# A four-layer graph network on one core: biases added by one-row matmuls, a neighbour product put back into its rounds, and unrolled overflow blocks put into loops

## The chip, the cores and the metric

The program runs on one core of a Trainium2 chip. The metric is the device time of one execution in microseconds (us); the profile's span is the time from the first to the last instruction of the program on that core.

## The reference

Four graph layers over N = 3125 nodes with D = 64 features and E = 100000 edges (`src`, `dst`, sorted by `dst`), each behind a layer norm and a ReLU, each added to the residual `x`:

```python
h = relu(layernorm(x)); x = x + L0(h)     # attention, 4 heads, then gelu(cat(out, h) @ W1.T + b1) @ W2.T + b2
h = relu(layernorm(x)); x = x + L1(h)     # two mean-aggregations:
    nbr_r = segment_sum(edge_attr, dst) / deg
    for W, b in ((W1, b1), (W2, b2)):
        nbr_x = segment_sum(h[src], dst) / deg
        h = relu(cat(h, nbr_x, nbr_r) @ W + b)
h = relu(layernorm(x)); x = x + L2(h)     # mean over edges of cat(local, nbr - local) @ W.T + b, 0 without edges
h = relu(layernorm(x)); x = x + L3(h)     # attention, 8 heads, self loops, layer norm, relu(. @ W1 + b1) @ W2 + b2, layer norm
```

## The kernel before

Nodes lie in NC = 25 chunks of 128 partitions. The program sorts the edges, gathers rows for the first attention (POOL issues indirect DMAs, VectorE computes, 54 blocks), then runs three *rounds* `r = 0, 1, 2` of the aggregations of L1 (twice) and L2, then the second attention (27 blocks) and its feed-forward part. Engines have programs of their own and meet at semaphores; the order inside an engine is the order in the text.

Names: PE is TensorE's matmul, PEld its weight load; `P` = 128; `acc` (four banks), `pw`, `pt` (two banks each) are PSUM; all else is SBUF. `Hn` is the normed layer input, `X` the residual, `CAT` the concatenation (128 wide) that goes through a product, `T` and `NRT` hold transposes, `nbr_r` the mean of the edge attributes, `bias` five bias rows, here copied to all 128 partitions.

A **round** multiplies one-hot matrices (read back from `mt_dram`, 50 half-rows of *cells*, then OVB = 30 *overflow blocks* of BT = 16 tiles) with the rows `hsp` (three bf16 parts of `Hn`).

- Cells (`cells_mm` L2046, `take_chunk` L1659) run in `quads`: four units written out, a loop of four a turn (L386), the rest written out.
- Overflow blocks (`rest_mm` on TensorE, `add_group` on VectorE) are written out in full by `flat`. TensorE loads 16 chunk numbers from `jtab` (L2055) into registers, then issues 16 matmuls of 192 columns in four groups of four (L2062), each with a register computation for its address; each group waits for `cadd`, VectorE's count of additions, so that its bank is free. VectorE loads four chunk numbers from `itab` (L1664), and for each group waits for `cmm` and `cadd` and adds the bank to the chunk's sum (L1672). In the written-out form the values waited for are constants. The DMAs that fill the ring of four slots are issued by SP in a loop of their own (L677).
- Then VectorE reduces the three parts (L1675, L1676) and releases TensorE (`ev`), which transposes `CAT` (`transposes` L1864, ScalarE copies the banks in `transposed` L846) and runs `product` (L1874): for each of the 25 chunks one fp32 matmul of 64 columns with its own weight load, which the profile shows as two passes (x50). VectorE waits for `lin`, adds what is missing, applies the ReLU and writes `hsp` for the next round (L1644 to L1647). `CAT[:, :, 0:D] = Hn` (L1653) stands at the head of the round.

The part of the L1 products that depends on `nbr_r` alone is done before round 0: after the last carries of the first attention TensorE transposes `nbr_r` into `pw`, multiplies it with `W1b` for both layers, and VectorE writes product plus bias to `NBW[0]` (L1616) and `NBW[1]` (L1620), and adds the bias of L0 to `X` (L1618). POOL's 50 gathers of end rows (L815) run at that time. Inside the rounds VectorE adds `NBW[r]` or the bias of L2 to the product (L1681). The bias of the last feed-forward product is added to `Hn` before its product's result is waited for.

## Time and profile before

| | us |
|---|---|
| median of 3 runs (5728.99 to 5733.51) | 5732.22 |
| the profiled execution, its own time | 5732.22 |
| its span in the profile | 5730.4 |
| rounds 0, 1 and 2, each from its first matmul to that of the next stage (3680.9, 3878.8, 4091.0, 4297.6) | 198, 212, 207 |

In the rows below times are us from the start of the span, counts follow an x, "idle before" stands in square brackets with what ended it. `PEldq` and `DVEq` are the sequencers of TensorE and VectorE: register computations, table loads, waits and branches, whose durations are in ns. The granted clock is a share of TensorE's full clock: 1.00 is 2.4 GHz and 0.50 is 1.2 GHz; a stretch with both shows a mean.

### The profile page before, as it was taken

How to read it: one execution, taken by the hardware profiler on the slowest of the kernel's cores; microseconds unless marked ns; L12 is line 12 of the kernel's file. 1: busy time of each engine (PE TensorE's matmuls, PEld its weight loads, DVE VectorE, ACT ScalarE, POOL GpSimd, SP SyncE). 2: the span in 40 equal slices, each digit the busy share in tenths (PEclk: the TensorE clock that was granted, in tenths of full speed). 3: DMA queues.
4: the chain of work that ended last, by engine and by line, in shares of the span. 5: the costliest groups of instructions: out<-in, count | busy, mean ns of one | idle time of the engine just before them, and what ended most of it. 6: DMA issues, size and time to landing. Idle time of an engine off the chain costs nothing.

```text
span 5730.4 us, 52212 instructions
## 1 busy us (share of the span) xinstructions
PE 2499.7 (44%) x13082; PEld 1701.9 (30%) x13082; DVE 4013.5 (70%) x6987; ACT 1264.6 (22%) x4424; POOL 3581.8 (63%) x3760
## 2 busy tenths in 40 slices
PE   1795101102211233324333355467653676777745
PEld 0571100001211222323232245355541232323314
DVE  9778888887875777878778786233342667767656
ACT  0000000000000111111111111000002777777741
POOL 2777777777777777777777774200006777777730
PEclk6555555555555555555555555699886888888875
DMA  6212121212222233333333332356541232322220
GB/s 243 57 54 57 48 56 48 75 32 60 52 64 59 72 77 82 78 80 79 81 85 78 81 91 54 103 170 213 165 119 28 82 84 76 91 76 83 83 93 19
DMA packets 392355, 476.99 MB, mean 83 GB/s; under 512 B 216403, under 2 KB 252309, under 8 KB 384966
## 3 DMA queue, kind: packets, MB, share of 16 engines
q1 hardware_dynamic: 136550, 279.94, 14.9%
q0 software_dynamic: 114832, 133.36, 11.4%
q10 hardware_dynamic: 140752, 61.28, 3.8%
q8 instruction: 74, 1.21, 0.1%
q14 instruction: 147, 1.20, 0.1%
HBM read 295.04 MB, written 179.24 MB: 83 GB/s over the span
## 4 chain that ended last, share of the span: by engine, by line
POOL 51%; issue 21%; DVE 15%; DMA 6%; PE 6%; DVEq 0%; ACT 0%; POOLq 0%; SPq 0%; ACTq 0%
POOL arena L785 37%; POOL rec_dram L742 11%; DMA oh<-mt_dram 2%; DVE OHX L1480 2%; DVE arena L1672 2%; PE acc L2062 1%; DMA V<-in_edge_attr_dram 1%; PE acc L2046 1%; DMA rec_dram<-V,rowst 1%; POOL own_dram L762 1%; PE acc L2008 1%; POOL arena L815 1%; DVE oh L1490 1%; DVE arena L1506 1%; DVE arena L1502 1%
## 5 line engine op out<-in xcount | busy, mean ns | idle before, releaser
L785 POOL DMA_INDIRECT arena<-tab_dram,jst x2592 | 2518.6, 972 | 778.1 <-issue 775.9
L742 POOL DMA_INDIRECT rec_dram<-V,rowst x784 | 836.1, 1066 | 232.0 <-issue 223.3
L735 POOL TENSOR_TENSOR pdum<-pdum 128x1 f32<-128x1 f32 x197 | 53.1, 270 | 948.2 <-DVE arena L1700 695.9
L2000 PE MATMUL pw<-OHX 128*128 128x128 bf16 x1632 | 210.3, 310 | 795.8 <-DVE OHX L1480 795.8
L2008 PE MATMUL acc<-arena,oh 128*128 128x64 f32 x1952 | 419.6, 415 | 252.9 <-DVE oh L1490 252.9
L2008 PEld LDWEIGHTS acc<-arena,oh 128*128 128x128 f32 x1952 | 409.8, 325 | 267.3 <-issue 267.3
L953 ACT ACTIVATE arena<-arena,ew 128x64 f32<-128x64 f32 x1728 | 417.8, 333 | 31.2 <-PE acc L2081 31.2
L953 ACT ACTIVATE OHX<-arena,ew 128x64 f32<-128x64 f32 x1728 | 417.8, 333 | 2.5
L2081 PE MATMUL acc<-OHX,ident 128*128 128x512 f32 x432 | 251.5, 748 | 370.6 <-ACT OHX L953 370.6
L2000 PEld LDWEIGHTS pw<-OHX 128*128 128x128 bf16 x1632 | 156.5, 140 | 847.2 <-DVE OHX L1480 847.2
L1502 DVE TENSOR_TENSOR arena<-arena,pt 128x1024 f32<-128x1024 f32 x108 | 131.8, 1221 | 381.4 <-DMA arena<-tab_dram,jst 379.3
L905 ACT ACTIVATE arena<-dc 128x476 f32<-128x476 f32 x54 | 57.2, 1060 | 958.6 <-DVE dc L1471 958.6
L875 ACT COPY V<-arena 128x8 f32 (+1 forms) x98 | 20.1, 205 | 1124.2 <-DMA rec_dram<-V,rowst 1051.4
L1947 PE MATMUL acc<-ident,oh 128*128 128x128 f32 x224 | 55.1, 428 | 487.7 <-DVE vdum L1280 487.7
L2081 PEld LDWEIGHTS acc<-OHX,ident 128*128 128x128 f32 x432 | 102.7, 245 | 518.6 <-issue 507.8
L1480 DVE TENSOR_TENSOR OHX<-pt,OHX 128x2048 bf16<-128x2048 bf16 x204 | 249.5, 1223 | 5.9
L1268 DVE TENSOR_TENSOR oh<-oh 128x256 f32<-128x256 f32 x528 | 227.8, 431 | 25.0 <-DVE oh L1268 0.5
L1672 DVE TENSOR_TENSOR arena<-arena,acc 128x192 f32 x360 | 127.7, 355 | 167.3 <-PE acc L2062 123.3
L2062 PE MATMUL acc<-V,oh 128*128 x1440 | 198.1, 258 | 96.0 <-DVE arena L1672 89.7
L1103 DVE TENSOR_TENSOR OHX<-pt,arena 128x364 bf16<-128x364 bf16 x336 | 178.8, 532 | 64.2 <-PE pt L1923 18.0
L1530 DVE TENSOR_REDUCE pt<-V 128x272 f32<-128x1088 f32 x108 | 219.9, 2036 | 3.7
L2046 PE MATMUL acc<-V,oh 128*128 128x192 bf16 x1875 | 174.7, 251 | 92.6 <-DMA oh<-mt_dram 51.5
(537 smaller groups left out, 6050.0 us busy)
## 6 DMA issues: line engine op xcount, KB each, us to landing
oh<-mt_dram SPq DMA_DIRECT2D x90, 512.0 KB, 3.6
arena<-tab_dram,jst POOLq DMA_INDIRECT x2592
arena<-rec_dram SPq DMA_DIRECT2D x122, 288.0 KB, 3.5
mt_dram<-oh ACTq DMA_DIRECT2D x272, 128.0 KB, 1.7
oh<-mt_dram SPq DMA_DIRECT2D x75, 416.0 KB, 4.0
oh<-mt_dram SPq DMA_DIRECT2D x75, 384.0 KB, 4.0
rows_dram<-V SPq DMA_DIRECT2D x27, 1056.0 KB, 4.0
rows_dram<-arena SPq DMA_DIRECT2D x27, 1056.0 KB
```

The lines of the kernel that those rows point to most:

```text
L742: gp.indirect_dma_start(rec[:, :], bass.IndirectOffsetOnAxis(ap=rowst[:, q, k:k + 1], axis=0), recst[:, q, k, :], None).then_inc(S[f"scat{ ...
L785: gp.indirect_dma_start(hd.G[:, a.r, j, :], None, table[:, :], row_of(jst[:, a.r, j:j + 1])).then_inc(S[f"{x}g{a.r}"], 16)
L953: last = A.activation(V3r[vslot[f]][:, (k * H3 + h) * D:(k * H3 + h + 1) * D], G3[:, a.r, t, 0:D], ACT.Copy, scale=ew[:, a.q, t * H3 + h:t ...
L1268: V.tensor_tensor(o[r], a[r], b[r], op).then_inc(S["v"], 1)
L1480: V.tensor_tensor(paired(mones[c.slot].rearrange("p o t n -> p (o t) n")), iota_pairs(2 * GT, P), SD[:, bass.ds(c.u * (4 * GT), 4 * GT)].r ...
L1530: ins = V.tensor_reduce(part.rearrange("p (x f) -> p f x", f=RB), V0[:, :, 2 * k:2 * k + 2].rearrange("p (f k) h e -> p f (h e) k", k=RK), ...
L1672: V.tensor_tensor(o, o, group_sum(g), ALU.add).then_inc(S["cadd"], 1)
L2000: last = nc.tensor.matmul(unit_bank(c.slot)[:, k // 2 * P:(k // 2 + 1) * P], mones[c.slot][:, 0, k, :], mones[c.slot][:, 1, k, :], start=k ...
L2008: last = nc.tensor.matmul(o, roh[:, c.q, k, :], RG[:, c.r, k, 0:D], start=False, stop=True, skip_group_check=True)
L2046: last = nc.tensor.matmul(group_sum(a.t // 2), mring[:, a.t % 4, k, :], hsp[:, j * (3 * D):(j + 1) * (3 * D)], start=j == 0, stop=j == NC ...
L2062: last = nc.tensor.matmul(group_sum(g), mring[:, slot, g * 4 + k, :], hsp[:, bass.ds(rows[g * 4 + k] * (3 * D), 3 * D)], start=k == 0, sto ...
L2081: last = nc.tensor.matmul(row_bank(2 * f + k // RK), ident[:], V3r[vslot[f]][:, k * 512:(k + 1) * 512], start=k % RK == 0, stop=k % RK == ...
```

## The change

- `product` gets an optional bias: after a chunk's matmuls one more, with weights `ones[0:1, :]` (one partition, 128 columns) and `bias[:, bk, :]` (one partition, 64 columns). It is used in five products: L0's second, the three of the rounds, and the last. `bias` shrinks to one partition. VectorE's additions of biases go.
- The `nbr_r` part goes back into the rounds: round 0 transposes `nbr_r` after `CAT`; the products of rounds 0 and 1 have a second matmul per chunk with `NRT` and `W1b`. `NBW` goes.
- The copy `CAT[:, :, 0:D] = Hn` moves from the head of a round to behind its last addition.
- The overflow blocks go through `quads` instead of `flat`, on TensorE and on VectorE: blocks 0 to 3 and 28, 29 written out, blocks 4 to 27 in a loop of six turns, in each of the three rounds. Inside, the values waited for and the tables' addresses are computed in registers.

```diff
-        NBW = [OHXf[:, k * NC * D:(k + 1) * NC * D]...]
-        bias = sb("bias", [P, 5, D])
+        bias = sb("bias", [1, 5, D])
-                sp.dma_start(bias[:, k, :], t[name].unsqueeze(0).to_broadcast([P, D])).then_inc(S["wts"], 16)
+                sp.dma_start(bias[:, k, :], t[name].unsqueeze(0)).then_inc(S["wts"], 16)
...
 # ScalarE
-            exponentials("a", [CX0[1], CX0[2], FC0])
-            transposed(D, NRT, pw)
-            exponentials("a", [FX0], 3)
+            exponentials("a", [CX0[1], CX0[2], FC0, FX0])
             transposed(2 * D)
             ff_up(0, ACT.Gelu, D, b1c0)
             sqrt_()
             transposed(2 * D)
+            transposed(D, NRT)
...
 # VectorE, before round 0
-            v.wait_ge(S["lin"], 3)
-            V.tensor_tensor(NBW[0], acc_n, bias_of(1), ALU.add).then_inc(S["act"], 1)
-            v.wait_ge(S["act"], 3)
-            link(V.tensor_tensor(X[:], X[:], bias_of(0), ALU.add))
-            v.wait_ge(S["lin"], 4)
-            link(V.tensor_tensor(NBW[1], acc_n, bias_of(2), ALU.add))
...
 # VectorE, rounds
-                link(V.tensor_copy(CAT[:, :, 0:D], Hn[:]))
...
-                flat(OVB, add_group)
+                quads(v, OVB, add_group)
                 v.wait_ge(S["cadd"], (r + 1) * ADDS)
+                link(V.tensor_copy(CAT[:, :, 0:D], Hn[:]))
                 link(V.tensor_reduce(XC, SUM3...))
...
-                link(V.tensor_tensor(XC, acc_n, NBW[r] if r < 2 else bias_of(3), ALU.add))
                 if r == 0:
-                    link(V.tensor_scalar(Hn[:], XC, 0.0, None, ALU.max))
+                    link(V.tensor_scalar(Hn[:], acc_n, 0.0, None, ALU.max))
...
                 if r == 1:
-                    link(V.tensor_scalar(XC, XC, 0.0, None, ALU.max))
+                    link(V.tensor_scalar(XC, acc_n, 0.0, None, ALU.max))
                 else:
-                    link(V.tensor_tensor(XC, XC, hasin..., ALU.mult))
+                    link(V.tensor_tensor(XC, acc_n, hasin..., ALU.mult))
...
-            link(V.tensor_tensor(XC, Hn[:], bias_of(4), ALU.add))
-            v.wait_ge(S["lin"], 10)
-            link(V.tensor_tensor(Hn[:], XC, acc_n, ALU.add))
+            v.wait_ge(S["lin"], 8)
+            link(V.tensor_tensor(Hn[:], Hn[:], acc_n, ALU.add))
...
 # TensorE
+                    if bk is not None:
+                        last = nc.tensor.matmul(o, ones[0:1, :], bias[:, bk, :], start=False, stop=True)
...
-            transposes(nbr_r[:], D, pw)
-            for k in range(2):
-                if k:
-                    pe.wait_ge(S["act"], 3)
-                product([(NRT, D, W1b[:, k, :])], D)
...
-            product([(T2, D, WT[0:D, 3, :])], D)
+            product([(T2, D, WT[0:D, 3, :])], D, 0)
...
-                flat(OVB, rest_mm)
+                quads(pe, OVB, rest_mm)
                 pe.wait_ge(S["ev"], 4 + r)
                 transposes(CAT, 2 * D)
-                product([(T, 2 * D, W1a[:, r, :] if r < 2 else WT[:, 4, :])], D)
+                if r == 0:
+                    transposes(nbr_r[:], D)
+                if r < 2:
+                    product([(T, 2 * D, W1a[:, r, :]), (NRT, D, W1b[:, r, :])], D, 1 + r)
+                else:
+                    product([(T, 2 * D, WT[:, 4, :])], D, 3)
...
-            product([(T2, 2 * D, F2[:])], D)
+            product([(T2, 2 * D, F2[:])], D, 4)
```

## Rows read from the trace of the kernel before

**Rows 1.** the page: the span, and the chain that ended last.

```profile
span 5730.4 us, 52212 instructions
...
POOL 51%; issue 21%; DVE 15%; DMA 6%; PE 6%; DVEq 0%; ACT 0%; POOLq 0%; SPq 0%; ACTq 0%
```

**Rows 2.** windows: stretch, length, busy us per engine (PE, PEld, DVE, ACT, POOL), clock.

```profile
3565.70:3576.70 11.00, 10.92 (x50) 10.74 (x50) 1.82 (x1) 0.00 (x0) 8.56 (x9) 0.50 0.16 28
...
3640.80:3648.00 7.20, 6.23 (x16) 1.69 (x16) 0.00 (x0) 5.83 (x9) 0.00 (x0) 1.00 0.00 0
3648.07:3656.56 8.49, 8.48 (x50) 8.29 (x50) 0.00 (x0) 1.25 (x1) 0.00 (x0) 0.66 0.00 0
...
3856.28:3862.60 6.32, 5.85 (x25) 4.61 (x25) 0.00 (x0) 3.66 (x7) 0.00 (x0) 0.51 0.00 0
3862.68:3868.50 5.82, 5.79 (x50) 5.66 (x50) 0.00 (x0) 0.00 (x0) 0.00 (x0) 1.00 0.00 0
...
4055.40:4061.60 6.20, 5.66 (x25) 4.51 (x25) 0.00 (x0) 3.68 (x7) 0.00 (x0) 0.60 0.00 0
...
4268.00:4274.70 6.70, 4.87 (x25) 3.78 (x25) 1.03 (x2) 3.51 (x7) 0.00 (x0) 0.70 0.00 0
...
5695.40:5706.40 11.00, 10.93 (x50) 10.74 (x50) 0.00 (x0) 0.00 (x0) 0.00 (x0) 0.50 0.01 1
```

**Rows 3.** timeline, 3556 to 3635 us: start, us, engine, line, idle before.

```profile
3576.75 1.82 DVE L1620 TENSOR_TENSOR OHX<-acc,bias 128x1600 f32<-128x1600 f32 x1 [9.23 <-PE acc L1874]
...
3618.59 0.94 POOL L815 DMA_INDIRECT arena<-rows_dram,rend_u  x1 [0.30 <-issue]
3621.62 0.26 DVE L1623 TENSOR_TENSOR arena<-arena 128x100 f32<-128x100 f32 x1 [43.05 <-DMA arena<-rows_dram,rend_u]
```

**Rows 4.** timeline around the seam of rounds 0 and 1.

```profile
3868.51 1.82 DVE L1681 TENSOR_TENSOR arena<-acc,OHX 128x1600 f32<-128x1600 f32 x1 [12.28 <-PE acc L1874]
3870.37 0.99 DVE L1683 TENSOR_SCALAR Hn<-arena 128x1600 f32<-128x1600 f32 x1
...
3878.71 1.81 DVE L1653 COPY arena<-Hn 128x1600 f32<-128x1600 f32 x1
3878.84 7.09 PEld L2046 LDWEIGHTS acc<-V,oh 128*128 128x128 bf16 x63 [10.51 <-DVE V L1647]
```

**Rows 5.** timeline of two overflow blocks in round 0.

```profile
3764.84 2.02 PEld L2062 LDWEIGHTS acc<-V,oh 128*128 128x128 bf16 x16 [1.19 <-issue]
...
3766.19 0.35 DVE L1672 TENSOR_TENSOR arena<-arena,acc 128x192 f32 x1 [0.21 <-PE acc L2062]
...
3768.06 2.00 PEld L2062 LDWEIGHTS acc<-V,oh 128*128 128x128 bf16 x16 [1.19 <-issue]
```

**Rows 6.** sequencer instructions by source line: count, ns min/median/max.

```profile
L2055 PEldq TENSOR_LOAD <-jtab x90: 1101/1103/1117, 3750.5 to 4255.5; - x90
...
L1664 DVEq TENSOR_LOAD <-itab x90: 338/343/594, 3750.6 to 4256.1; - x90
...
L2062 PEldq FUSED_REGOPS  x1440: 46/46/51, 3751.7 to 4258.5; - x180
...
L386 PEldq COMPARE_BRANCH  x38: 76/208/223, 3692.0 to 5394.6; - x38
...
L371 PEldq EVENT_SEMAPHORE  x312: 51/51/8827, 1942.9 to 5512.6; - x156
L371 PEldq ALU_OP  x82: 32/32/36, 3888.3 to 5394.4; - x82
```

**Rows 7.** waits of DVE in the last attention (us in total, times, longest).

```profile
DVE arena L1453 <- issue: 13.0, 4, 3.4
```

**Rows 8.** weight loads by form: count, busy us, mean ns.

```profile
L1874 PEld LDWEIGHTS acc<-F,arena 128*128 128x128 f32 x50 | 10.7, 332 | 1.9 <-ACT arena L857 1.9
...
L1976 PEld LDWEIGHTS acc<-zrow 1*128 1x128 f32 x8 | 2.5, 326 | 3.5 <-issue 3.5
```

**Rows 9.** timeline at the start: TensorE waits for the weights.

```profile
31.68 0.71 PE L1851 MATMUL pt<-ident,OHX 64*64 64x64 f32 x5 [31.68 <-DMA b1c<-in_L_gnn_b_dram]
```

More of the change, by code:

```diff
@@ L256, in build @@
         NRT = OHXf[0:D, 0:2 * NC * D]
-        NBW = [OHXf[:, k * NC * D:(k + 1) * NC * D].rearrange("p (c d) -> p c d", d=D) for k in (2, 3)]
         SUM3 = area(0, 3)
@@ L477, in recs_to_load @@
             return [Recs(a.i, 2 * a.t + j) for j in range(2)]
-        def flat(n, body):
-            for t in range(n):
-                body(Group(t // 4, t % 4))
         def first_attention(eng, body):
@@ L839, in _, with transposed @@
             ntc, nln = [0], [0]
-            def transposed(K, dst=None, frm=pt):
+            def transposed(K, dst=None):
                 for b in range(-(-NC // 4)):
@@ L845, in transposed @@
                     bank = (ntc[0] % 2) * 512
-                    A.copy((T if dst is None else dst)[0:K, b * 512:b * 512 + m], frm[0:K, bank:bank + m]).then_inc(S["tc"], 1)
+                    A.copy((T if dst is None else dst)[0:K, b * 512:b * 512 + m], pt[0:K, bank:bank + m]).then_inc(S["tc"], 1)
                     ntc[0] += 1
@@ L889, in _, with exponentials @@
                 act.wait_ge(S[f"scat{q}"], SG * 16 * GT)
-            def exponentials(x, bufs, done=0):
+            def exponentials(x, bufs):
                 for k, buf in enumerate(bufs):
-                    act.wait_ge(S[x + "cx"], done + k + 1)
+                    act.wait_ge(S[x + "cx"], k + 1)
                     A.activation(buf, buf, ACT.Exp).then_inc(S[x + "cb"], 1)
@@ L1610, in _ @@
             V.tensor_copy(FM, Mn).then_inc(S["afd"], 1)
-            def bias_of(k):
-                return bias[:, k, :].unsqueeze(1).to_broadcast([P, NC, D])
-            v.wait_ge(S["lin"], 3)
-            V.tensor_tensor(NBW[0], acc_n, bias_of(1), ALU.add).then_inc(S["act"], 1)
-            v.wait_ge(S["act"], 3)
-            link(V.tensor_tensor(X[:], X[:], bias_of(0), ALU.add))
-            v.wait_ge(S["lin"], 4)
-            link(V.tensor_tensor(NBW[1], acc_n, bias_of(2), ALU.add))
             v.wait_ge(S["aeg"], 2 * NC * 16)
@@ L1639, in _ @@
             V.tensor_copy(CAT[:, :, D:2 * D], Hn[:]).then_inc(S["ev"], 1)
-            v.wait_ge(S["lin"], 5)
+            v.wait_ge(S["lin"], 3)
             link(V.tensor_tensor(X[:], X[:], acc_n, ALU.add))
@@ L1679, in _ @@
                 V.memset(vdum[:, 0:1], 0.0).then_inc(S["ev"], 1)
-                v.wait_ge(S["lin"], 6 + r)
-                link(V.tensor_tensor(XC, acc_n, NBW[r] if r < 2 else bias_of(3), ALU.add))
+                v.wait_ge(S["lin"], 4 + r)
                 if r == 0:
-                    link(V.tensor_scalar(Hn[:], XC, 0.0, None, ALU.max))
+                    link(V.tensor_scalar(Hn[:], acc_n, 0.0, None, ALU.max))
                     split_rows()
@@ L1686, in _ @@
                 if r == 1:
-                    link(V.tensor_scalar(XC, XC, 0.0, None, ALU.max))
+                    link(V.tensor_scalar(XC, acc_n, 0.0, None, ALU.max))
                 else:
-                    link(V.tensor_tensor(XC, XC, hasin[:].unsqueeze(2).to_broadcast([P, NC, D]), ALU.mult))
+                    link(V.tensor_tensor(XC, acc_n, hasin[:].unsqueeze(2).to_broadcast([P, NC, D]), ALU.mult))
                 link(V.tensor_tensor(X[:], X[:], XC, ALU.add))
@@ L1694, in _ @@
             V.memset(vdum[:, 0:1], 0.0).then_inc(S["ev"], 1)
-            v.wait_ge(S["lin"], 9)
+            v.wait_ge(S["lin"], 7)
             link(V.tensor_copy(AS[:], acc[:, 0:NC * 2 * H3].rearrange("p (c h) -> p c h", h=2 * H3)))
@@ L1855, in _, with transposes @@
             ntp, nln, nup = [0], [0], [0]
-            def transposes(src, K, into=pt):
+            def transposes(src, K):
                 for b in range(-(-NC // 4)):
@@ L1863, in transposes, with product @@
                     for j in range(min(4, NC - 4 * b)):
-                        last = nc.tensor.transpose(into[0:K, bank + j * P:bank + (j + 1) * P], src[:, 4 * b + j, :], ident[:])
+                        last = nc.tensor.transpose(pt[0:K, bank + j * P:bank + (j + 1) * P], src[:, 4 * b + j, :], ident[:])
                     last.then_inc(S["tp"], 1)
                     ntp[0] += 1
-            def product(parts, width):
+            def product(parts, width, bk=None):
                 pe.wait_ge(S["tc"], ntp[0])
@@ L1873, in product @@
                     for n, (TL, K, R) in enumerate(parts):
-                        last = nc.tensor.matmul(o, TL[0:K, c * P:(c + 1) * P], R, start=n == 0, stop=n == len(parts) - 1)
+                        last = nc.tensor.matmul(o, TL[0:K, c * P:(c + 1) * P], R, start=n == 0, stop=n == len(parts) - 1 and bk is None)
+                    if bk is not None:
+                        last = nc.tensor.matmul(o, ones[0:1, :], bias[:, bk, :], start=False, stop=True)
                 last.then_inc(S["lin"], 1)
```

## The prediction

> **What bounds the kernel now.** I read the page first: the span, and the chain that ended last. Half of that chain is POOL, which issues gathers for the two attentions [rows 1]. The change touches nothing there, so shares of the whole kernel say little; what counts is the stretch from 3540 to 4300 us, where POOL stops after its end rows, and the last product. So the second view is windows over that stretch: length, busy time and granted clock of each product and of the transposes before it [rows 2]. The third is the timeline at the places that are edited: the gap under POOL's gathers [rows 3], the seam between two rounds [rows 4] and the overflow blocks [rows 5]. The reader should see that in a seam the engines take turns: TensorE's product is one of the links, VectorE waits for it, so each pass added to a product is on the path. In the overflow blocks TensorE is the bound: it sits idle 1.19 us between blocks for "issue" and VectorE waits for it. The last views are the sequencers' instructions behind that idle time [rows 6], and a long loop in the last attention [rows 7].
>
> **What leaves the gap before round 0: nothing gained.** The `nbr_r` products and `NBW` end at 3576.75 + 1.82 = 3578.6 us, while VectorE waits for POOL's gathers, the last of them issued at 3618.59, until 3621.62 [rows 3]. Their cover is 43 us deep. Taking them away gives 0; a POOL issue that ran beside a VectorE addition may get back a microsecond at most, which I leave in the range. The addition of L0's bias to `X` goes from under the same cover, and that of the last product's bias from under TensorE's transposes.
>
> **Passes added to products.** Each product is 50 passes and takes 5.8 us at clock 1.00, 0.116 us a pass (at 3862.68 [rows 2]); at clock 0.50 it takes 10.9 us, 0.218 us a pass, with 64 rows of weights as with 128 (at 3565.70 and 5695.40 [rows 2]). The bias matmul loads one row of 128 columns. The nearest load of one row, at another place, took 326 ns beside 332 ns for a full one [rows 8], so I price a bias pass like any other. Its bounds are 0 and 0.218 us.
>
> Which clock holds? In L0 it stood at 1.00 for the 7.2 us ahead of the product, and the product's mean was 0.66: (0.66 - 0.50) / 0.50 x 8.49 = 2.7 us at 1.00, the rest at 0.50, though TensorE was busy throughout. So there it was granted for 9.9 us, and the work that followed did not keep it. I take 10 us for each product of the rounds too, from the rise, which the mean of the transposes' stretch places:
> - L0: 50 passes more, all behind the fall: 50 x 0.218 = +10.9.
> - Round 0: the rise comes at the end of `CAT`'s transposes (0.51 over 6.32 us [rows 2]). Then the transposes of `nbr_r`, +6.3 by the same row. 3.6 us are left at 1.00, 31 passes; 119 of 150 at 0.218 are 25.9. 29.5 - 5.8 = +23.7.
> - Round 1: 0.60 over 6.2 us, so 1.2 us of the ten are used; 8.8 us, 76 passes, then 74 x 0.218 = 16.1: 24.9 - 5.8 = +19.1.
> - Round 2: 0.70 over 6.7 us uses 2.7; 7.3 us, 63 passes, then 37 x 0.218 = 8.1: 15.4 - 5.8 = +9.6.
> - The last product, at 0.50 throughout: +10.9.
>
> Together +74.2, and 6.3 for the transposes. Lower bound for passes: clock 1.00 in L0 and the rounds, 5.8 + 11.6 + 11.6 + 5.8, and 10.9 at the end, +45.7. Upper bound: 0.50 for all passes of the rounds, 10.9 + 26.9 + 26.9 + 16.0 + 10.9 = +91.6.
>
> **VectorE in the seams.** The copy to `CAT` took 1.81 us at the head of round 1 while TensorE had begun at 3878.84 [rows 4]: it was hidden, because VectorE has nothing to do until the first unit is done. Behind the last addition VectorE is the only engine that works, and TensorE waits for it: 3 x (1.81 + 0.04) = +5.6. What goes: in rounds 0 and 1 an addition of 1.82 and a maximum of 0.99 from SBUF become one maximum that reads `acc`. The addition that reads `acc` takes 1.82 [rows 4]; no maximum from there is shown, its bounds are 0.99 and 1.82, and I take 1.82: -1.0 each. In round 2 one addition of 1.82 goes. Together -3.9.
>
> **The loops.** In the written-out form a block takes 3.22 us (3764.84 to 3768.06 [rows 5]): 16 matmuls with a register computation each, 2.02 us or 0.126 us a piece, and 1.19 us idle, of which the table load is 1.10 [rows 6]. All of it is the sequencer's time, so anything it is given in addition counts. In the loop it must also compute the table's address, the value for the slot's wait and four values for `cadd`: 6 instructions. The shortest such instruction lasts 32 ns, the computation in a matmul's address 46 [rows 6], and 0.126 us is the whole pace with weights and matmul, so each costs between 0.03 and 0.126. VectorE's gap between additions, 0.21 us [rows 5], holds two sequencer instructions; by that I take 0.10: 0.6 us a block. At a turn's end come an addition, the branch (208 ns) and a new start, some 0.4 us by the same pace, 0.1 a block. So +0.7 us for each of 3 x 24 blocks: +50.4. From below: three computations at 0.05 and 0.07 for the turn, 0.22, +16. From above: a wait of its own (51 ns) and a computation for each value of `cadd`, 0.21 for each of four, and 0.3: 1.14, +82. VectorE gets eight such values a block, but computes them while its addition of 0.35 us runs; it takes 4 x 0.56 + 0.34 = 2.6 us a block, under TensorE's 3.9. Queued behind TensorE's waits is only its own next group. SP's loads have until then more time, not less.
>
> **The start.** `bias` loads one partition instead of 128. TensorE waits until 31.68 us for all weights [rows 9], while VectorE's counting, of which the later matmuls have need, goes on behind it; 0.
>
> **Sum**, against the profiled execution's own time, 5732.2, which is also the median: 74.2 + 6.3 + 5.6 - 3.9 + 50.4 = +132.6, 5864.8 us.
>
> **Rivals.**
> 1. *The bias passes are almost free*, since one row of 64 columns is little work. 250 passes at some 0.2 less: -47 or so, 5818. Against it stand rows 8: the load is the pass, and it goes by columns.
> 2. *The sequencer's extra work is hidden* and the loops cost nothing: 5814. For it would speak a queue that is full; the 1.19 us of idle array before each block says that it is empty.
> 3. *The loops stall at their branch.* In the last attention VectorE's loop, whose turn is some 500 instructions long, sat idle for "issue" 13.0 us in 4 turns, at most 3.4 [rows 7]. Five taken branches in each of three rounds at 3.4 us are +51: 5916. Against it: the new turn is five times shorter, and the branches on TensorE took at most 223 ns without such gaps. The Trainium skill (Runtime: NRT & Kernel Launch, Instruction fetch mechanics) says that a taken branch whose target isn't in the two pages held of the instructions must wait for a fetch; by that rule a turn that fits would go without, one that straddles pages badly would not. Rows 7 agree with it for the long loop.
> 4. *Not slower*: written-out code is what TensorE waits for, and its table load of 1.10 us is in truth slow because instructions are fetched at the same time; the loop would shorten it. Place: the 1.19 us before each block. The rest of the change costs 82.2, so the looped blocks would have to shrink by 1.14 us each. Were the load to fall to VectorE's 0.34 [rows 6], that gives 72 x 0.76 = 55, 5759, still slower; all of the 1.19 gives 5729. Against it: 1.10 us for 16 registers and 0.34 for 4 is the same cost per register, and 1101 to 1117 ns is no spread of a fetch.
>
> **How the numbers follow.** Forecast 0.74, rival 1 0.09, rival 2 0.05, rival 3 0.08, rival 4 0.04 (of it 0.02 below, 0.01 within 0.2%). Low end: 45.7 + 6.3 + 1.7 + 16 = +70, 5802; it also holds rivals 1 and 2. High end: 91.6 + 6.3 + 1.7 + 82 = +182, 5914; it holds half of rival 3. Range 5800 to 5915. 0.2%, 11.5 us, is about what a measurement of this kernel can tell from no change. Slower 0.96, same 0.02, faster 0.02.
>
> **What would show it.** TensorE's product in round 0 at x150, 25 to 33 us long, with a mean clock near 0.6; L0's and the last one at x100 and 11 us longer; an L1653-like copy ahead of the reduction in each round; a pitch of 3.9 us between table loads inside the loops and 3.2 outside; the gap before round 0 still ending at 3621 to 3622. A pitch of 3.3, a bias pass well under 0.1 us, or a clock that stays at 1.00 through the long products would bring the time down to the low end; idle "issue" of 3 us at branches would bring it up.

## The result, and the profile after

The changed kernel took 5926.8 us (median of 4 runs, 5918.0 to 5931.2) against 5732.5 us for the kernel before (4 runs, 5729.0 to 5733.5). The ratio is 1.0338, with a 95% interval from 1.0320 to 1.0356: 3.4% slower. The forecast was 5865, with a range up to 5915. The sign was right; of the loss of 194 us, 133 had been foreseen.

The page of the kernel after, the span and the chain that ended last. TensorE's share of the chain has gone from 6% to 11%, and the product's two lines are now in it by name, L1854 (the product's own matmul) and L1856 (the bias matmul). L2039 is the matmul of the overflow blocks.

```profile
span 5923.7 us, 53534 instructions
...
POOL 50%; issue 20%; DVE 13%; PE 11%; DMA 5%; ACT 0%; POOLq 0%; DVEq 0%; SPq 0%; ACTq 0%
POOL arena L779 35%; POOL rec_dram L736 11%; PE acc L2039 4%; DMA oh<-mt_dram 2%; DVE OHX L1473 2%; PE acc L1854 2%; PE acc L1856 1%; PE acc L2023 1%; POOL own_dram L756 1%; DMA V<-in_edge_attr_dram 1%; DMA rec_dram<-V,rowst 1%; PE acc L1990 1%; DVE oh L1483 1%; DVE arena L1495 1%; DVE V L1515 1%
```

Windows over the five products of the kernel after (L0, the three rounds, the last), and over the transposes of round 0. They answer to [rows 2].

```profile
3647.25:3676.58 29.33, 29.32 (x100) 23.62 (x100) 0.00 (x0) 1.25 (x1) 0.00 (x0) 0.53 0.00 0
3892.30:3903.10 10.80, 9.43 (x50) 6.97 (x50) 0.00 (x0) 7.04 (x14) 0.00 (x0) 0.72 0.00 0
3903.10:3947.82 44.72, 44.71 (x150) 36.11 (x150) 0.00 (x0) 0.00 (x0) 0.00 (x0) 0.52 0.00 0
4156.54:4201.86 45.32, 45.31 (x150) 36.57 (x150) 0.00 (x0) 0.00 (x0) 0.00 (x0) 0.51 0.00 1
4425.53:4455.07 29.54, 29.53 (x100) 23.83 (x100) 0.00 (x0) 0.00 (x0) 0.00 (x0) 0.53 0.00 1
5868.80:5899.70 30.90, 30.90 (x100) 24.95 (x100) 0.00 (x0) 0.00 (x0) 0.00 (x0) 0.50 0.00 0
```

The numbers of passes are the expected ones, x100 and x150. Their time is not: 100 passes at a clock of 0.50 took 30.9 us, where 50 had taken 10.93 [rows 2]. And the weight loads (PEld) are busy for less than the matmuls' time, 24.95 of 30.90 us, though nothing is waited for. Before, the two were nearly equal (10.74 and 10.93).

The timeline of TensorE's weight loads in L0's product. Each row is one matmul with its two passes.

```profile
3659.34 0.50 PEld L1854 LDWEIGHTS acc<-WT,arena 64*128 64x128 f32 x2
3659.95 0.49 PEld L1856 LDWEIGHTS acc<-bias,ones 1*128 1x128 f32 x2
3660.57 0.50 PEld L1854 LDWEIGHTS acc<-WT,arena 64*128 64x128 f32 x2
3661.18 0.49 PEld L1856 LDWEIGHTS acc<-bias,ones 1*128 1x128 f32 x2
```

The loads last 0.50 us, then 0.11 us pass without one, and the next matmul starts at a pace of 0.61 us. Before, a matmul of two passes took 0.44 us at this clock (10.93 / 25, [rows 2]) and its loads followed one another. So a matmul takes 0.17 to 0.18 us more: 0.11 is the pause, and the rest lies in the pair of loads itself, busy for 0.50 us where it had been 0.43 (10.74 / 25). The pause stands ahead of every matmul, and at every one the number of weight rows changes: 64, 1, 64, 1. The same form by form, for round 0's product: the idle time before each of the three forms is 2.8 us (3.3 for the first, which also waited for ScalarE), 25 times 0.11. A single load is as long with one row as with 128.

```profile
L1854 PEld LDWEIGHTS acc<-W1a,arena 128*128 128x128 f32 x50 | 12.1, 300 | 3.3 <-ACT OHX L840 0.5
L1854 PEld LDWEIGHTS acc<-W1b,OHX 64*128 64x128 f32 x50 | 12.1, 300 | 2.8
L1856 PEld LDWEIGHTS acc<-bias,ones 1*128 1x128 f32 x50 | 11.9, 295 | 2.8
```

VectorE in the seam behind round 0, and the end of the gap ahead of round 0, in the timeline of the kernel after; they answer to [rows 3, 4].

```profile
3620.81 0.26 DVE L1606 TENSOR_TENSOR arena<-arena 128x100 f32<-128x100 f32 x1 [69.45 <-DMA arena<-rows_dram,rend_u]
...
3882.80 1.82 DVE L1656 COPY arena<-Hn 128x1600 f32<-128x1600 f32 x1
3884.65 5.65 DVE L1657 TENSOR_REDUCE arena<-arena 128x1600 f32<-128x4800 f32 x1
...
3947.85 1.82 DVE L1664 TENSOR_SCALAR Hn<-acc 128x1600 f32<-128x1600 f32 x1 [55.57 <-PE acc L1856]
```

The copy stands on the path, 1.85 us a round. The maximum that reads `acc` takes 1.82, as assumed. The gap ends at 3620.81 instead of 3621.62.

TensorE's table load by source line, first the kernel before, then the kernel after, each for round 0: 30 loads whose first and last start 94.0 us apart, and 109.0 us.

```profile
L2055 PEldq TENSOR_LOAD <-jtab x30: 1101/1103/1117, 3750.5 to 3844.5; - x30
```

```profile
L2032 PEldq TENSOR_LOAD <-jtab x30: 1102/1107/1117, 3769.4 to 3878.4; - x30
```

Rounds 1 and 2 show 109.0 as well. So the 193.3 us between the two spans can be laid out whole:

| part | predicted | measured | from |
|---|---|---|---|
| five products | +74.2 | +143.0 | 179.8 - 36.8, windows and [rows 2] |
| 72 looped blocks | +50.4 | +45.0 | 3 x 15.0 |
| transposes of `nbr_r` in round 0 | +6.3 | +4.4 | 10.8 - 6.4 |
| copy to `CAT` | +5.6 | +5.6 | 3 x 1.85 |
| VectorE behind the products | -3.9 | -3.9 | 1.82 each |
| gap before round 0 | 0 | -0.8 | 3620.81 - 3621.62 |
| sum | +132.6 | +193.3 | |

Between each two neighbouring products too, these parts agree with the two traces to within 1 us. Almost all of the miss is the first row of this table.

### The profile page after: what moved, and what is told of

It reads as the page before. It is cut to its first block, busy times and chain, and to the rows that moved or that the text cites. A ratio compares the mean times of both kernels' runs of the same rounds, so it can differ in the third digit from the quotient of the medians.

```text
span 5923.7 us, 53534 instructions
## 1 busy us (share of the span) xinstructions
PE 2662.1 (45%) x13332; PEld 1808.8 (31%) x13333; DVE 4000.1 (68%) x6981; ACT 1264.8 (21%) x4424; POOL 3582.9 (60%) x3760
## 4 chain that ended last, share of the span: by engine, by line
POOL 50%; issue 20%; DVE 13%; PE 11%; DMA 5%; ACT 0%; POOLq 0%; DVEq 0%; SPq 0%; ACTq 0%
POOL arena L779 35%; POOL rec_dram L736 11%; PE acc L2039 4%; DMA oh<-mt_dram 2%; DVE OHX L1473 2%; PE acc L1854 2%; PE acc L1856 1%; PE acc L2023 1%; POOL own_dram L756 1%; DMA V<-in_edge_attr_dram 1%; DMA rec_dram<-V,rowst 1%; PE acc L1990 1%; DVE oh L1483 1%; DVE arena L1495 1%; DVE V L1515 1%
## 5 line engine op out<-in xcount | busy, mean ns | idle before, releaser
L2039 PE MATMUL acc<-V,oh 128*128 x1440 | 233.5, 320 | 107.0 <-DVE arena L1653 92.4
```

Source lines behind the costliest of these rows:

```text
L2039: last = nc.tensor.matmul(group_sum(g), mring[:, slot, g * 4 + k, :], hsp[:, bass.ds(rows[g * 4 + k] * (3 * D), 3 * D)], start=k == 0, sto ...
```

## The experiments

Three causes could make the pause. Theory A: the number of weight rows changes. Theory B: a pass must wait when it accumulates onto the columns that the matmul just before it wrote. Theory C: a one-row matmul is slow by itself. The loops had their own question, what in them costs 0.63 us a block. Each time below is a median; the ratio is to the kernel before on the same chip.

**Loops written out again (e1).** On the changed kernel:

```
-                quads(v, OVB, add_group)
+                flat(OVB, add_group)
-                quads(pe, OVB, rest_mm)
+                flat(OVB, rest_mm)
```

> The changed kernel with the overflow blocks written out again on both engines; all else stays. Theory of the prediction (a looped block costs TensorE's sequencer more register work, and nothing more): 72 blocks x 0.63 us, the +15.0 us a round that the two traces show, come back, 5926.8 - 45 = 5882, and the products stay as long as they are in the changed kernel (r0 44.7 us). Rival (the loops also spoil the clock of the products behind them): the products of the rounds get shorter as well, by up to half of what they lost, 5850 or less. Rival (the blocks are slower because of the clock, which falls to 0.50 in the loops, and it would fall anyway): less than 20 us come back.

Measured: 5882.5 us, ratio 1.0255 (1.0238 to 1.0272), 44.3 us less than the changed kernel. The 30 table loads of round 0 take 94.0 us again, the products stay at 29.5, 45.2, 45.5, 29.6 and 30.9 us. So the loops cost 45 us and do nothing to the products behind them.

**Biases back on VectorE (e2).** On the changed kernel, the one-row matmuls go; `nbr_r`'s part stays in the products:

```
-                    if bk is not None:
-                        last = nc.tensor.matmul(o, ones[0:1, :], bias[:, bk, :], start=False, stop=True)
...
+                link(V.tensor_tensor(XC, acc_n, bias_of(1 + r), ALU.add))
```

> The changed kernel with the biases added on VectorE again and all one-row matmuls gone (250 passes fewer); the product of nbr_r stays in rounds 0 and 1, as do the loops. The passes that are left in L0, round 2 and the last product should stream at their old pace (8.5, 5.8 to 11 and 10.9 us). Theory A (a pass is slow when the number of weight rows differs from that of the matmul before it): rounds 0 and 1, with 128 and 64 rows in turn, keep 0.30 us a pass at clock 0.50, about 29 us each; products together 84 instead of 180 us, 5927 - 96 + 4 for VectorE = 5835. Theory B (a pass is slow when it accumulates onto the columns that the matmul just before it wrote): the same, 5835. Theory C (only the one-row matmul is slow): rounds 0 and 1 stream, 20 to 21 us each, 5927 - 113 + 4 = 5818.

Measured: 5841.1 us, 1.0187 (1.0170 to 1.0204). The products of rounds 0 and 1, where rows of 128 and 64 alternate without any one-row matmul:

```profile
3882.70:3912.76 30.06, 30.05 (x100) 24.26 (x100) 0.00 (x0) 0.00 (x0) 0.00 (x0) 0.52 0.00 0
4123.81:4152.97 29.16, 29.16 (x100) 23.53 (x100) 0.00 (x0) 0.00 (x0) 0.00 (x0) 0.54 0.00 0
4378.03:4383.83 5.80, 5.79 (x50) 5.66 (x50) 0.00 (x0) 0.00 (x0) 0.00 (x0) 1.00 0.00 0
```

100 passes with 128 and 64 rows in turn take as long as 100 with 64 and 1. Theory C falls; round 2, with one form again, is back at 5.8.

**Same number of rows (e3).** On the changed kernel, the same count of passes, but no change of rows in any product:

```
-                        last = nc.tensor.matmul(o, ones[0:1, :], bias[:, bk, :], start=False, stop=True)
+                        last = nc.tensor.matmul(o, row0[0:parts[0][1], :], bias[0:parts[0][1], bk, :], start=False, stop=True)
...
-                    product([(T, 2 * D, W1a[:, r, :]), (NRT, D, W1b[:, r, :])], D, 1 + r)
+                    product([(T, 2 * D, W1a[:, r, :]), (NRTF, 2 * D, W1b[:, r, :])], D, 1 + r)
```

> The changed kernel with the same number of passes, but each bias matmul has as many rows as the product's own matmul ahead of it (a matrix whose first row is ones and the rest zeros, against the bias in all partitions), and the weights of the nbr_r part are padded with zero rows from 64 to 128. So the number of rows never changes within a product; the accumulation onto the same columns stays. Theory A (change of row number): every pass streams at 0.218 us at clock 0.50 and 0.116 at 1.00; products 20 + 30 + 30 + 18 + 22 = 120 instead of 180 us, 5867. Theory B (same columns): no change, 5920 to 5932. Theory C (the one-row matmul itself): as A.

Measured: 5833.1 us, 1.0174 (1.0157 to 1.0191), 94 us less than the changed kernel with not one pass less. Windows over the products of the rounds and the last one:

```profile
3884.88:3901.85 16.97, 16.96 (x150) 16.82 (x150) 0.00 (x0) 0.00 (x0) 0.00 (x0) 1.00 0.00 1
4112.27:4129.24 16.97, 16.96 (x150) 16.82 (x150) 0.00 (x0) 0.00 (x0) 0.00 (x0) 1.00 0.01 2
4354.84:4366.22 11.38, 11.38 (x100) 11.24 (x100) 0.00 (x0) 0.00 (x0) 0.00 (x0) 1.00 0.01 1
...
5777.54:5799.14 21.60, 21.59 (x100) 21.41 (x100) 0.00 (x0) 0.00 (x0) 0.00 (x0) 0.50 0.00 1
```

Loads and matmuls are again busy side by side (16.82 and 16.96). At a clock of 0.50, 100 passes take 21.6 us instead of 30.9: the change of rows cost 0.093 us a pass. Theory B falls with this run, since all the accumulation is still there. The gain is larger than the 60 us expected, because the expectation reckoned with a clock that falls in mid-product, and it stood at 1.00 through all three products of the rounds.

**Another bank (e4).** On the changed kernel; it leaves the biases out of the result:

```
-                        last = nc.tensor.matmul(o, TL[0:K, c * P:(c + 1) * P], R, start=n == 0, stop=n == len(parts) - 1 and bk is None)
+                        last = nc.tensor.matmul(o, TL[0:K, c * P:(c + 1) * P], R, start=n == 0, stop=n == len(parts) - 1)
-                        last = nc.tensor.matmul(o, ones[0:1, :], bias[:, bk, :], start=False, stop=True)
+                        last = nc.tensor.matmul(pt[:, 0:D], ones[0:1, :], bias[:, bk, :], start=True, stop=True)
```

> The changed kernel with each one-row bias matmul writing to a PSUM bank of its own, apart from the product's, as a group by itself: the same instructions in the same order with the same rows, but nothing accumulates onto the bias matmul's neighbour. It leaves the biases out of the result. Theory A (change of row number): no change, 5920 to 5932. Theory B (same columns): L0, round 2 and the last product stream, 100 passes x 0.218 = 20 to 22 us each instead of 29 to 31, and of rounds 0 and 1 the pairs between W1a and W1b stay slow: products about 138 instead of 180 us, 5885. Theory C: no change.

Measured: 5929.2 us, 1.0336 (1.0319 to 1.0353); the products take 29.4, 45.5, 44.3, 29.3 and 30.9 us, as in the changed kernel. Theory B is out from the other side too: L0's, round 2's and the last product no longer accumulate onto a neighbour's columns at all, and none of them is shorter by more than 0.3 us.

**Which numbers of rows count as the same? (e6, e11)** On the kernel of e3, only row numbers differ:

```
+            BR = (33, 128, 65, 96, 65)
...
-                        last = nc.tensor.matmul(o, row0[0:parts[0][1], :], bias[0:parts[0][1], bk, :], start=False, stop=True)
+                        last = nc.tensor.matmul(o, row0[0:BR[bk], :], bias[0:BR[bk], bk, :], start=False, stop=True)
```

> The kernel of e3_same_rows (bias matmul with a first row of ones), but with row numbers that differ: L0's product 64 with a bias matmul of 33 rows; round 0 128, 65 (nbr_r), 128; round 1 128, 96 (nbr_r), 65; round 2 128 with 100; the last product 128 with 65. Theory A1 (any change of the number of rows stops the overlap): the products are as long as in the changed kernel, 29, 45, 45, 29, 31 us, and the time is 5927, save round 0's step from bias to W1a, both of 128 rows. Theory A2 (what matters is a class of rows, up to 64 or up to 128, that the numbers fall in): every pass streams, 18, 17, 17, 11 and 22 us as in e3_same_rows, and the time is 5833. If only some of the five are fast, their row numbers tell where the classes end.

Measured: 5850.0 us, 1.0212 (1.0195 to 1.0229), 17 us over e3. The windows over L0, rounds 0 and 1 and the last product:

```profile
3646.76:3664.00 17.24, 17.24 (x100) 17.05 (x100) 0.00 (x0) 1.25 (x1) 0.00 (x0) 0.64 0.00 0
3892.85:3909.81 16.96, 16.96 (x150) 16.82 (x150) 0.00 (x0) 0.00 (x0) 0.00 (x0) 1.00 0.00 1
4119.75:4149.43 29.68, 29.68 (x150) 29.49 (x150) 0.00 (x0) 0.00 (x0) 0.00 (x0) 0.55 0.00 1
...
5799.40:5821.00 21.60, 21.59 (x100) 21.41 (x100) 0.00 (x0) 0.00 (x0) 0.00 (x0) 0.50 0.00 1
```

64 with 33, and 128 with 65 and with 96: all stream, with the loads busy all of the time (round 2, 128 with 96 rows and not with 100 as its expectation has it, took 11.38 us at 1.00 too). Round 1 is 12.7 us longer than in e3, and that only because the clock was 0.55 there; it is most of the 17 us between the two kernels.

The other side of the edges, the kernel with `BR = (32, 128, 96, 64, 32)` and `nbr_r`'s part at 128 rows:

> The kernel of e3_same_rows with other row numbers for the bias matmul, one look at the passes: L0 64 with 32; round 0 128, 128, 128; round 1 128, 128, 96; round 2 128 with 64; the last product 128 with 32. Theory A2 (the row numbers fall in classes whose upper ends are 32, 64 and 128; 33 with 64, 65 with 128 and 100 with 128 streamed in e6_row_classes): L0, round 2 and the last product are slow, a pause before each change and 0.29 to 0.31 us a pass, 29, 29 and 31 us; rounds 0 and 1 stream, 17 to 32 us. Rival (only a single row is apart, all others up to 64 belong together): L0 streams, 18 us.

Measured: one run, 5890.0 us. L0 (64 with 32), round 1 (128, 128, 96), round 2 (128 with 64), the last (128 with 32):

```profile
3650.27:3677.88 27.61, 27.60 (x100) 22.26 (x100) 0.00 (x0) 1.25 (x1) 0.00 (x0) 0.58 0.00 0
...
4133.72:4163.91 30.19, 30.19 (x150) 30.00 (x150) 0.00 (x0) 0.00 (x0) 0.00 (x0) 0.54 0.00 1
4388.84:4417.49 28.65, 28.65 (x100) 23.12 (x100) 0.00 (x0) 0.00 (x0) 0.00 (x0) 0.56 0.00 1
...
5833.30:5864.21 30.91, 30.90 (x100) 24.95 (x100) 0.00 (x0) 0.00 (x0) 0.00 (x0) 0.50 0.00 0
```

32 beside 64 pauses where 33 beside 64 did not, and 64 beside 128 pauses where 65 did not. Here the busy time of PEld tells the two apart at a glance: 30.00 of 30.19 us in round 1, which streams at a low clock, and 23.12 of 28.65 in round 2, which pauses. So 33 to 64 rows are one class as far as tried and 65 to 128 another, with edges between 32 and 33 and between 64 and 65. Whether all numbers up to 32 are one class was not tried: 1 and 32 rows each stood beside 64 or 128, not beside each other.

**Parts apart (e7).** On the changed kernel, the bias first in four wide matmuls, then all 25 chunks of one part, then all of the next:

```
+                if bk is not None:
+                    for b in range(0, NC, 8):
+                        m = min(8, NC - b)
+                        nc.tensor.matmul(acc[:, b * D:(b + m) * D].rearrange("p (c d) -> p c d", d=D), ones[0:1, :],
+                                         bias[:, bk, :].unsqueeze(1).to_broadcast([1, m, D]), start=True, stop=True, skip_group_check=True)
+                for n, (TL, K, R) in enumerate(parts):
+                    for c in range(NC):
...
```

> The changed kernel with each product in another order: first the bias into all columns, as four one-row matmuls of up to 512 columns; then W1a's part of all 25 chunks, then W1b's part of all 25. The arithmetic is the same, the number of rows changes twice or three times in a product instead of at every matmul. Theory A (change of rows): the 50 or 100 passes stream at 0.112 us at clock 1.00, the eight wide passes cost 0.2 to 0.45 us each: about 11, 15, 15, 9 and 14 us instead of 29, 45, 45, 29, 31, together 116 us less, 5811. Theory B (accumulation): W1b's part accumulates onto columns written 25 matmuls before, so it would stream as well, so this run tells nothing on B; it tells whether the change can be had without its cost. Theory C (one-row matmul slow in itself): 4 instead of 25 of them, so L0, round 2 and the last as by A, but rounds 0 and 1 too: no difference.

Measured: 5844.7 us, 1.0193 (1.0176 to 1.0210), 82 us less than the changed kernel; expected were 116. The products take 14.9, 26.6, 24.8, 13.9 and 16.7 us, 97 in all. The theory holds (a change of rows once or twice in a product instead of at each matmul), and two terms of the estimate don't: the eight wide passes took 4.07 us in L0, and the clock in the rounds was 0.52 to 0.61, not 1.00.

**Which engine's loop? (e8, e9)** Two kernels, each the kernel before with one engine's overflow blocks in a loop:

```
-                flat(OVB, rest_mm)
+                quads(pe, OVB, rest_mm)
```

> The kernel before with the overflow blocks of TensorE alone in a loop; VectorE's are still written out. Theory of the prediction (the cost of the loops is register work of TensorE's sequencer): all of it, +45 us, 5778. Rival (VectorE's loop, which must compute eight values a block for its waits, holds TensorE up): under +20 us here, and the rest in e9_loop_vector.

```
-                flat(OVB, add_group)
+                quads(v, OVB, add_group)
```

> The kernel before with the overflow blocks of VectorE alone in a loop; TensorE's are still written out. Theory of the prediction: VectorE needs some 2.6 us for a looped block, TensorE 3.2 for a written-out one, so nothing shows: 5733 within 8 us. Rival (VectorE's register work is in the path, since each addition frees the bank for the next group): +10 us or more, with idle issue on VectorE between additions.

Measured: TensorE's alone 5783.2 us, 1.0083 (1.0063 to 1.0102); VectorE's alone 5736.9 us, 1.0006 (0.9996 to 1.0015), no difference. The table loads of a round span 109.0 us in the first and 94.0 in the second. All of it is TensorE's. What its sequencer was given in addition, by source line in the first of the two:

```profile
L2060 PEldq ALU_OP  x216: 32/32/36, 3766.9 to 4303.3; - x108
L2060 PEldq FUSED_REGOPS  x72: 42/42/42, 3766.2 to 4301.5; - x72
...
L2055 PEldq FUSED_REGOPS  x72: 60/60/60, 3765.0 to 4300.2; - x72
```

For each of 72 blocks these are 3 + 1 + 1 instructions, and one more for the slot's wait: six, as counted. They last 32 to 60 ns, and each moves what follows by some 0.09 us: where one stands in front of a group's first matmul, the gap between the weight loads is 0.08 to 0.13 us in place of 0.03. The table load is as long in the loop as outside, 1107 and 1103 ns.

**One wait a block (e12).** Is it the count of instructions? The kernel of e8 with one value computed for `cadd` in place of four:

```
-                        pe.wait_ge(S["cadd"], r * ADDS + NC + (max(done - 3, 0) if isinstance(done, int) else done - 3))
+                        if g == 0:
+                            pe.wait_ge(S["cadd"], r * ADDS + NC + done)
```

> The kernel of e8_loop_tensor (the kernel before with TensorE's overflow blocks in a loop), but TensorE waits once a block for the additions, ahead of its first group, for all additions of the block before. So a looped block computes one value for that wait instead of four. Theory of the prediction (every instruction given to TensorE's sequencer costs about 0.1 us): 3 of 6 go, 72 x 0.27 = 20 us less than e8_loop_tensor, 5763. Rival (the loop is slower because the clock falls to 0.50 in it, or because of its branches): within 5 us of e8_loop_tensor, 5783. The stricter wait itself should cost nothing, since the last addition ends while the table is loaded.

Measured: 5764.3 us, 1.0048 (1.0032 to 1.0063), 19 us under e8. The 30 loads take 102.7 us, 6.3 us less than in e8, 0.26 a looped block for three instructions:

```profile
L2055 PEldq TENSOR_LOAD <-jtab x30: 1102/1106/1117, 3753.8 to 3856.5; - x30
```

The clock was no part of it, though over the overflow blocks of round 0 it was 1.00 in the kernel before, 0.70 in e8 and 0.68 here. Within this trace a turn of four looped blocks took 14.33 us where the clock stood at 1.00 throughout (3810.61 to 3824.94) and 14.31 where it stood at 0.50 throughout (4033.76 to 4048.07): where the sequencer sets the pace, a slower array is hidden by it.

**The copy alone (e10).** On the kernel before:

```
             for r in range(3):
-                link(V.tensor_copy(CAT[:, :, 0:D], Hn[:]))
...
                 v.wait_ge(S["cadd"], (r + 1) * ADDS)
+                link(V.tensor_copy(CAT[:, :, 0:D], Hn[:]))
```

> The kernel before with one edit: the copy of Hn into CAT is made behind the last overflow addition instead of at the head of each round. Theory of the prediction (at the head it is hidden, behind the last addition it is on the path): 3 x 1.87 = +5.6 us, 5739. Rival (it delays nothing, or frees the head of the round by as much): 5733. The difference is near what the measurement can tell; in the trace the seam from the last addition to the reduction must show the copy, 1.8 us, ahead of L1675's reduction.

Measured: 5746.4 us, 1.0018 (1.0009 to 1.0027), 5 to 15 us slower; its trace has the copy ahead of the reduction, 1.82 us at 3849.45. Slower as expected, in a size that agrees with 5.6 us at the low end of the interval.

**The idea without its costs (e13, e14).** On the kernel before: `nbr_r`'s part goes into PSUM ahead of the wait for VectorE, the bias is the 65th row of its weights.

```
+                pe.wait_ge(S["cadd"], (r + 1) * ADDS)
+                if r < 2:
+                    for c in range(NC):
+                        nc.tensor.matmul(acc[:, c * D:(c + 1) * D], NRT1[:, c * P:(c + 1) * P], W1b[:, r, :], start=True, stop=True, skip_group_check=True)
...
                 pe.wait_ge(S["ev"], 4 + r)
                 transposes(CAT, 2 * D)
```

> The change's idea without its costs, on the kernel before: loops written out, the copy at the head. The nbr_r part is computed into PSUM in rounds 0 and 1 too, but ahead of the wait for VectorE, while VectorE reduces the sums (7.5 us, against 50 passes x 0.112 = 5.6 at clock 1.00), from nbr_r transposed once in the gap under POOL's gathers; the bias of rounds 0 and 1 is row 65 of that part's weights against a row of ones, so it costs no pass; round 2's is written by eight wide one-row passes in the same place; L0's and the last one stay on VectorE. The product then accumulates 50 passes of 128 rows in one run. Expected by the theory of row classes (65 rows stream like 128, nothing alternates): one VectorE pass of 1.0 us less in rounds 0 and 1 and 1.8 in round 2, 5733 - 4 = 5729. Rival (the extra passes use up the time at clock 1.00, so that the product behind them runs at 0.50): +5 us in each of three seams, 5744.

Measured: 5741.6 us, 1.0005 (0.9996 to 1.0014), no difference. This form begins a new sum at every chunk, and the `nbr_r` part and the bias of most chunks are missing from its result. The next one begins a sum once a bank, `start=c % 8 == 0`, and has them:

> The kernel of e13_folded with one flag mended: e13_folded began the sum anew at every chunk of the early part, by which PSUM dropped what was written to the same bank before, so that the nbr_r part and the bias of most chunks were missing from its result; this one begins once a bank. Same instructions in the same order, so the same time as e13_folded, 5736 to 5746, no difference from the kernel before that can be told. Rival (VectorE's 3.8 us less show after all): 5729.

Measured: 5740.2 us, 1.0009 (1.0000 to 1.0018). No version of the change beats the kernel before. Round 0's early part and its product:

```profile
3851.43:3860.02 8.59, 8.59 (x51) 8.59 (x52) 7.52 (x3) 0.00 (x0) 0.00 (x0) 0.65 0.16 46
3865.78:3871.58 5.80, 5.79 (x50) 5.66 (x50) 0.00 (x0) 0.00 (x0) 0.00 (x0) 1.00 0.00 0
```

In round 0 VectorE was ready at 3858.98 and the early part ended at 3860.02. In round 1 it took 9.70 us and ended 2.1 us behind VectorE. In the trace of e13 it ended 2.4 and 2.3 us behind. So 3.1 to 4.7 us are lost, about as much as the 3.8 that VectorE saved. The rival, that the extra passes use up the time at clock 1.00, is not shown: the product of round 1 did take 8.56 us at a clock of 0.65 in e14, but all three took 5.8 in e13, and one of the three took 8.4 to 8.8 us in each of e8, e9 and e10 as well, which have no early part.

**The biases alone, with and without the change of rows (e15, e16).** Two kernels on the kernel before that differ only in the rows of the bias matmul. The first:

```
+                    if bk is not None:
+                        last = nc.tensor.matmul(o, ones[0:1, :], bias[0:1, bk, :], start=False, stop=True)
```

> The kernel before with one part of the change alone: the five biases by one-row matmuls, 50 passes more in each of five products; nbr_r, the loops and the copy stay as before. Theory A (row classes): each product of 100 passes as long as in the changed kernel, L0 +20.8, three rounds +23.7 each, the last +20.0, less 1.8 for VectorE's addition in round 2: +110, 5846. The prediction's pricing (a bias pass like any other, 10 us at clock 1.00): +10.9, +7, +8, +10, +10.9, less 1.8: +45, 5781.

and the second:

```
+                    if bk is not None:
+                        last = nc.tensor.matmul(o, row0[0:parts[0][1], :], bias[0:parts[0][1], bk, :], start=False, stop=True)
```

> The kernel of e15_bias_one_row with the bias matmuls at 64 or 128 rows, as many as the product's own. Same passes, same places. Theory A: 18, 11.4 in each round at clock 1.00, 21.6: +9.5 + 3 x 5.6 + 10.7 - 1.8 = +35, 5771. If the clock falls in a product of the rounds, that one costs up to 10 us more. The difference to e15_bias_one_row, 75 us by this, is the price of the row classes with what they do to the clock; within it, the part of the clock is read from the granted clock of each product.

Measured: 5843.8 us, 1.0190 (1.0174 to 1.0206), and 5768.1 us, 1.0055 (1.0039 to 1.0070): +110 and +34, expected +110 and +35; the prediction's pricing of a pass would have made the first +45. The traced execution of the second was the slowest of its four, 5778.3 us of 5761.5 to 5778.3, so its windows show more than its median does. The products of the first, L0 to last:

```profile
3646.55:3674.51 27.96, 27.96 (x100) 22.57 (x100) 0.00 (x0) 1.25 (x1) 0.00 (x0) 0.57 0.00 0
3881.63:3911.79 30.16, 30.16 (x100) 24.34 (x100) 0.00 (x0) 0.00 (x0) 0.00 (x0) 0.52 0.00 1
4106.11:4135.74 29.63, 29.63 (x100) 23.94 (x100) 0.00 (x0) 0.00 (x0) 0.00 (x0) 0.53 0.00 1
4343.89:4372.74 28.85, 28.85 (x100) 23.29 (x100) 0.00 (x0) 0.00 (x0) 0.00 (x0) 0.55 0.00 1
...
5787.68:5818.59 30.91, 30.90 (x100) 24.95 (x100) 0.00 (x0) 0.00 (x0) 0.00 (x0) 0.50 0.00 1
```

and of the second:

```profile
3647.08:3665.23 18.15, 18.15 (x100) 17.97 (x100) 0.00 (x0) 1.25 (x1) 0.00 (x0) 0.60 0.00 0
3873.01:3884.39 11.38, 11.38 (x100) 11.24 (x100) 0.00 (x0) 0.00 (x0) 0.00 (x0) 1.00 0.00 1
4078.71:4090.09 11.38, 11.38 (x100) 11.24 (x100) 0.00 (x0) 0.00 (x0) 0.00 (x0) 1.00 0.01 1
4300.47:4319.95 19.48, 19.48 (x100) 19.29 (x100) 0.00 (x0) 0.00 (x0) 0.00 (x0) 0.56 0.00 1
...
5731.91:5752.54 20.63, 20.62 (x100) 20.44 (x100) 0.00 (x0) 0.00 (x0) 0.00 (x0) 0.53 0.00 1
```

Together 147.5 and 81.0 us for the same 500 passes. Of the 66.5 us between them, the change of rows is about 500 x 0.093 = 46.5, by its price at clock 0.50, and the other 20 go with the lower clock of the first.

## Why the prediction missed, step by step

- **The bound and the place.** Right: TensorE's product is a link of each seam, and whatever was added to it came out in the span.
- **The gap before round 0.** Right: nothing gained from the work under POOL's gathers but 0.8 us.
- **The price of a pass.** Wrong, and this is the miss. The step was "I price a bias pass like any other. Its bounds are 0 and 0.218 us", and the same price was given to the passes of `nbr_r`. It rested on [rows 8]: a load of one row lasts as long as a full one. That is so in the kernel after as well, 295 ns beside 300. But the duration of a load isn't the pace of a stream. [rows 2] had the pace only for products of a single form, and in the new products the form changes at each matmul. A pass cost 0.31 us at clock 0.50 (30.90 / 100) where 0.218 was the upper bound. The old passes became dearer too, since the pause stands ahead of them as well. With no change of class, e16, a pass costs what the prediction said.
- **The size of that.** 600 passes x 0.093 = 56 us, by the price at clock 0.50, at which most of them ran. The rest of the 69 us is the next step.
- **The clock in the products.** Wrong in size and in form. "I take 10 us for each product of the rounds" gave 2.7 + 3.6 + 8.8 + 7.3 = 22.4 us at 1.00. In the kernel after, the clock fell at 3649.25, 3905.25, 4157.84 and 4427.49, after 2.00 + 2.15 + 1.30 + 1.96 = 7.4 us in the four products, and stood at 0.50 for the rest of each. 15.0 us less at 1.00, in which by the prediction's own prices 1.88 times as many passes fit, are 13 us. With the 56 that is 69, as much as was missed. Nor is ten microseconds a constant of streaming products: in e3 the clock stood at 1.00 through 17 us in two of them, in e6 it was 0.55 on the mean in one just like them. From one product of 8.5 us [rows 2] that could not be told.
- **Transposes, copy, maximum.** Copy and maximum right: +5.6 for +5.6, and 1.82 us. The transposes of `nbr_r` were priced too high, +6.3 by the row of `CAT`'s at clock 0.51 for +4.4: they ran at 1.00, and their loads are half as wide (128x64).
- **The loops.** Right: six instructions at about 0.1 us, and the turn's end. 0.63 us a block for 0.7, in all 45.0 for 50.4. The measured price of one is 0.09. That it came so close is in part luck: the 0.10 was taken from a gap of VectorE, whose end [rows 5] put down to TensorE's matmul, and not from a row of TensorE's sequencer.
- **Rival 1**, bias passes almost free, went the other way: a bias pass costs as much as its neighbours, 0.31 us, and makes them dearer. **Rival 2**, loops for nothing, fell with e8 and e12. **Rival 3**, a stall at the branch: a block at a turn's end takes 4.15 to 4.4 us beside 3.7 to 3.8, 0.4 to 0.6 more, the price of the branch and the new start, and no 3.4. By the Trainium skill (Runtime: NRT & Kernel Launch, Instruction fetch mechanics) a taken branch waits only where its target isn't in the pages held; for this short turn the trace agrees. **Rival 4**, a shorter table load in the loop: 1107 ns, unchanged.
- **The range.** Its upper end put all passes at 0.50 and the loops at their dearest, 5914. The true terms were inside for the loops and the clock, and outside for the pass: no bound had been set on what a change of form does between two matmuls, though the diff shows that the form changes ahead of each of 300 matmuls.

What stays open: why the clock holds in one streaming product and not in the next. It was 1.00 or about 0.55 for the same 150 passes, and no run here forced the one or the other. A low clock does go with the change of rows: all fifteen products with a pause in the rounds of the traces (the kernel after, e1, e2, e4, e11, e15) had a mean of 0.51 to 0.56. How the pause would bring that about is not shown, and the parts-apart kernel e7, which mostly streams, had 0.52 to 0.61 in its rounds too. Open too is which of its operands a matmul's class belongs to, since weights and moving rows are always equal in number here.

## What to carry to other kernels

The time of a matmul taken from a stream of equal matmuls holds only behind an equal one. Before pricing an added matmul, compare its weight rows with its neighbours': keep all of a stream in one class (33 to 64, or 65 to 128 rows), pad with zero rows, which cost a pass no time in the stream (e3, e16), or put a bias in as one more row of an operand, or do one form for all chunks and then the next. And where a sequencer sets the pace, count the register instructions that a loop adds on each engine; here 0.09 us each, on the one engine that was the bound.

## What the runs showed of the hardware

- Weight loads of matmuls in the same class of rows follow one another without a break (0.43 us a matmul of two passes at clock 0.50, 0.23 at 1.00). At each change of class there is a pause of 0.11 us in the loads (0.07 at 1.00), and the matmul takes 0.61 us (0.36 at 1.00, 3903.10 to 3903.83 in the trace after, two matmuls). The pairs tried: 64|1, 128|64, 128|1, 64|32 and 128|32 pause; 64|33, 128|65, 128|96 and equal numbers don't.
- The Trainium skill (TensorE: Matmul & The Clock Gate, The mechanism) says that a weight load is drawn ahead of matmuls in flight when it goes to a row group that doesn't conflict or to the background buffer. All loads here begin at row 0, so every two of them share rows. By the first condition none of them would overlap, yet those of one class do, at 0.43 us a matmul; only those of different classes pause. Whether the background buffer is the reason no run shows.
- The same page (LDWEIGHTS) says that a load's time goes by its columns and not by its rows. The trace agrees, 295 ns for one row and 300 for 128; only the pause beside it isn't in that number.
- The products that pause ran at a mean clock of 0.50 to 0.58 in every window shown here. Of the eleven streaming products of 100 or 150 passes in the rounds of e3, e6, e11 and e16, eight ran at 1.00 and three at 0.54 to 0.56.
